# Latent attention: transposes of two tiles back to back in every second unit, values seven units behind

### Which function is being tuned?

```python
q_hk = (hidden_q @ Wq.T).reshape(b, s, H, K)
q_big = jnp.einsum('bshk,hkq->bshq', q_hk, w_kc_q)
q_r = jnp.einsum('bshq,hqr->bhsr', q_big, W_qr)
k_r = jnp.einsum('bld,hdr->bhlr', kv_rope, W_kr)
scores = jnp.einsum('bhsr,bhlr->bhsl', q_r, k_r)
attn = jax.nn.softmax(scores, axis=-1)
ctx_c = jnp.einsum('bhsl,bld->bhsd', attn, kv_rope)
ctx_lat = jnp.einsum('bhsd,hkd->bshk', ctx_c, w_kc_kv)
out = ctx_lat.reshape(b, s, H * K) @ Wo.T
```

### Which lines change?

The transposes of tiles j-4 and j-3 are both issued in unit j where j is even, and none where j is odd; ScalarE's high parts and VectorE's low parts of the two tiles move with them. The values product goes from six units behind to seven, and with it the split of its result (from j % 4 == 2 to 3). On VectorE the reciprocal of tile j is in unit j, behind maximum, low parts and the addition to the accumulator, where it was at the head of unit j+1; the addition stands ahead of it, the split of the values' result behind it. On the sync engine the first two loads of x for the next batch are issued at the head of the stage, and the wait for the stores of rows and columns goes from ahead of the first batch to ahead of its load of keys.

```diff
--- before.py
+++ after.py
@@ -1020,7 +1020,7 @@
 
 
     UNITS, HEADS, ITERS = 32, 8, B * H // 8
-    TURN_LAG, PV_LAG, OUT_LAG = 2, 6, 23
+    PV_LAG, OUT_LAG = 7, 23
     QUAD = 4
     with ExitStack() as ctx:
         sb, ps, _ = ring(ctx, nc)
@@ -1144,6 +1144,10 @@
                 return None
             return at
 
+        def turned_tiles(n, j):
+
+            return [at for lag in (4, 3) if j % 2 == 0 and (at := lagged(n, j, lag)) is not None]
+
         def next_pair(n, j):
 
             if j >= UNITS or (isinstance(n, int) and n == ITERS - 1 and j >= UNITS - 8):
@@ -1238,6 +1242,8 @@
             x2 = scr["x2"].rearrange("(b t p) c -> b t p c", b=B, p=P)
             x3 = x_out.rearrange("(b t p) c -> b t p c", b=B, p=P)
 
+            for t in range(2):
+                load_next(0, t)
             sp.sem_inc(kvT_loaded, 16)
             for s in range(2):
                 sp.sem_inc(w_loaded[s], 32)
@@ -1255,8 +1261,6 @@
                 sp.wait_ge(cols_lo, b + 1)
                 sp.dma_start(scr["kvT"][b], flat(cT[:, 2 + b])).then_inc(cols_stored, 16)
             sp.wait_ge(kr_stored, 16)
-            sp.wait_ge(rows_stored, 16 * (B - 1))
-            sp.wait_ge(cols_stored, 16 * (B - 1))
 
             def batch(b, first=False, last=False):
                 for p in range(HP):
@@ -1266,12 +1270,15 @@
                     if p == HP - 1 and not last:
 
                         sp.wait_ge(k_mm, HP * (b + 1))
+                        if first:
+                            sp.wait_ge(rows_stored, 16 * (B - 1))
+                            sp.wait_ge(cols_stored, 16 * (B - 1))
                         load_keys(b + 1)
                     if not (last and p >= HP - 2):
 
                         sp.wait_ge(q_mm, g + 1)
                         load_pair(p % 2, (p + 2) % HP)
-                    if not last and p % 4 < 2:
+                    if not last and p % 4 < 2 and not (first and p < 2):
                         load_next(b, p // 4 * 2 + p % 4)
                     if not last and p % 4 >= 2:
                         store_next(b, p // 4 * 2 + p % 4 - 2)
@@ -1384,9 +1391,9 @@
                         ins = pe.matmul(ps_s[:, j % 2, :], q_st[:, pair % 2, h, t * P:(t + 1) * P], k_st[:, pair % 2, h, x, :],
                                         start=(x == 0), stop=(x == 1))
                     ins.then_inc(s_mm, 1)
-                if (at := lagged(n, j, TURN_LAG)) is not None:
-                    pe.wait_ge(normed, u - TURN_LAG + 1)
-                    after(pe, pT_lo, u - TURN_LAG - 1)
+                for at in turned_tiles(n, j):
+                    pe.wait_ge(normed, UNITS * n + at + 1)
+                    after(pe, pT_lo, UNITS * n + at - 1)
                     for c in range(TPB):
                         ins = pe.transpose(ps_p[:, at % 2, c * P:(c + 1) * P], prob[:, at % 4, c * P:(c + 1) * P], ident[:])
                     ins.then_inc(turned, 1)
@@ -1492,8 +1499,8 @@
 
             def unit(n, j):
                 u = UNITS * n + j
-                if (at := lagged(n, j, TURN_LAG)) is not None:
-                    act.wait_ge(turned, u - TURN_LAG + 1)
+                for at in turned_tiles(n, j):
+                    act.wait_ge(turned, UNITS * n + at + 1)
                     g = HEADS * n + at // 4
                     if at % 4 == 0:
                         after(act, pv_mm, TPB * (g - 1))
@@ -1504,7 +1511,7 @@
                     after(act, turned, u - 3)
                     act.activation(prob[:, j % 4, :], ps_s[:, j % 2, :], ACT.Exp, bias=nmax[:, j % 4:j % 4 + 1],
                                    accum_out=rsum[:, j % 4:j % 4 + 1]).then_inc(exp_done, 1)
-                if j % 4 == 2 and (at := lagged(n, j, PV_LAG + 4)) is not None:
+                if j % 4 == 3 and (at := lagged(n, j, PV_LAG + 4)) is not None:
                     g = HEADS * n + at // 4
                     act.wait_ge(pv_mm, TPB * (g + 1))
 
@@ -1587,22 +1594,15 @@
 
             def unit(n, j):
                 u = UNITS * n + j
-                if (at := lagged(n, j, 1)) is not None:
-                    invert(n, at)
                 k, i = ahead(n, j)
                 if j < UNITS:
                     dve.wait_ge(s_mm, u + 1)
                     dve.tensor_reduce(nmax[:, j % 4:j % 4 + 1], ps_s[:, j % 2, :], AX_X, ALU.max, negate=True).then_inc(max_done, 1)
-                if (at := lagged(n, j, TURN_LAG)) is not None:
-                    dve.wait_ge(pT_hi, u - TURN_LAG + 1)
+                for at in turned_tiles(n, j):
+                    dve.wait_ge(pT_hi, UNITS * n + at + 1)
                     slot, cols = (at // 4) % 2, slice((at % 4) * P, (at % 4 + 1) * P)
                     dve.tensor_tensor(pT[:, slot, 1, :, cols], ps_p[:, at % 2, :].rearrange("p (c n) -> p c n", n=P),
                                       pT[:, slot, 0, :, cols].bitcast(F32), ALU.subtract).then_inc(pT_lo, 1)
-                if j % 4 == 2 and (at := lagged(n, j, PV_LAG + 4)) is not None:
-                    g = HEADS * n + at // 4
-                    dve.wait_ge(c_hi, g + 1)
-                    slot = (at // 4) % HEADS
-                    dve.tensor_tensor(cT[:, slot, 1, :], ps_c[:, (at // 4) % 2, :], cT[:, slot, 0, :].bitcast(F32), ALU.subtract).then_inc(c_lo, 1)
                 if j % 4 == 3 and (at := out_step(n, j - 1)) is not None:
                     quad, t, _ = at
                     q_index = UNITS // 16 * n + quad
@@ -1610,6 +1610,13 @@
                     dve.wait_ge(acc_loaded[t], 16 * (q_index // (H // QUAD) + 1))
                     dve.wait_ge(added, TPB * q_index + t) if not isinstance(n, int) or n or quad or t else None
                     dve.tensor_tensor(acc[:, t, :], ps_o[:], acc[:, t, :], ALU.add).then_inc(added, 1)
+                if j < UNITS:
+                    invert(n, j)
+                if j % 4 == 3 and (at := lagged(n, j, PV_LAG + 4)) is not None:
+                    g = HEADS * n + at // 4
+                    dve.wait_ge(c_hi, g + 1)
+                    slot = (at // 4) % HEADS
+                    dve.tensor_tensor(cT[:, slot, 1, :], ps_c[:, (at // 4) % 2, :], cT[:, slot, 0, :].bitcast(F32), ALU.subtract).then_inc(c_lo, 1)
                 if (np := next_pair(n, j)) is not None:
                     prepare(np[0], np[1], j % 8)
                 if isinstance(n, int) and n == ITERS - 1 and j >= UNITS:
```

### What does the profiler show before the change?

The page is one execution under the profiler, slowest core; times in us unless marked ns, Lnnn a source line. Parts: engine busy times, 40 slices in busy tenths (PEclk is TensorE's granted clock), DMA queues, the critical chain, the costliest instruction groups (busy, mean ns, idle before and its releaser), DMA issues. The chain is left out here.

```text
span 1265.1 us, 18091 instructions
## 1 busy us (share of the span) xinstructions
PE 1103.0 (87%) x5493; PEld 819.2 (65%) x5493; DVE 942.9 (75%) x1771; ACT 716.0 (57%) x1451; POOL 444.3 (35%) x410
## 2 busy tenths in 40 slices
PE   5556679988644899999999999999999999978998
PEld 1245444444232677878878788788877878757886
DVE  5889868999553767777777767777777677757874
ACT  4877886776532656565555655656555555622221
POOL 3642004665561434333333334333333343300000
PEclk9966779999766999999999999999999999998999
DMA  8546782010127362673743655554654564111101
GB/s 296 165 155 216 265 284 84 21 47 34 58 54 231 118 200 63 179 241 90 239 153 100 211 186 151 184 177 151 177 168 146 160 213 134 67 52 41 42 34 50
DMA packets 81891, 178.34 MB, mean 141 GB/s; under 512 B 9997, under 2 KB 33063, under 8 KB 81447
## 3 DMA queue, kind: packets, MB, share of 16 engines
q1 hardware_dynamic: 80071, 171.84, 43.3%
q0 software_dynamic: 1760, 5.77, 1.6%
HBM read 108.35 MB, written 34.62 MB: 113 GB/s over the span
## 5 line engine op out<-in xcount | busy, mean ns | idle before, releaser
L1328 POOL TENSOR_TENSOR l_prob<-l_prob,l_rinv 128x512 f32<-128x512 f32 x256 | 266.4, 1041 | 458.9 <-DVE l_rinv L1586 458.9
L1500 ACT ACTIVATE l_pT<-l_psp 128x512 fp32r<-128x512 f32 x256 | 153.5, 600 | 219.0 <-PE l_psp L1391 218.9
L1404 PE MATMUL l_psc<-l_pT,l_kv 128*128 128x512 f32 x768 | 240.6, 421 | 0.0
L1505 ACT ACTIVATE l_prob<-l_pss,l_nmax 128x512 f32<-128x512 f32 x256 | 175.7, 686 | 85.5 <-DVE l_nmax L1595 81.5
L1595 DVE TENSOR_REDUCE l_nmax<-l_pss 128x1 f32<-128x512 f32 x256 | 174.7, 683 | 57.6 <-PE l_pss L1384 55.1
L1599 DVE TENSOR_TENSOR l_pT<-l_psp,l_pT 128x512 fp32r<-128x512 f32 x256 | 176.4, 689 | 46.4 <-ACT l_pT L1500 44.7
L1418 PE MATMUL l_pso<-l_outw,l_cT 128*128 128x512 f32 x768 | 208.2, 394 | 3.1 <-DVE l_acc L1612 3.1
L1391 PE MATMUL l_psp<-ident,l_prob 128*128 128x128 f32 x1024 | 157.7, 277 | 24.1 <-POOL l_prob L1328 22.4
L1391 PEld LDWEIGHTS l_psp<-ident,l_prob 128*128 128x128 f32 x1024 | 123.3, 141 | 76.1 <-POOL l_prob L1328 47.4
L1418 PEld LDWEIGHTS l_pso<-l_outw,l_cT 128*128 128x128 f32 x768 | 143.0, 188 | 39.5 <-DVE l_acc L1612 5.6
L1384 PE MATMUL l_pss<-l_kst_or_e_vw,l_qst 128*128 128x512 f32 x512 | 163.6, 401 | 3.1 <-ACT l_prob L1505 3.1
(11 more groups left out here) (230 smaller groups left out, 1781.5 us busy)
## 6 DMA issues: line engine op xcount, KB each, us to landing
l_kst_or_e_vw<-l_kpair SPq DMA_DIRECT2D x128, 256.0 KB, 4.4
l_outw<-s_b SPq DMA_DIRECT2D x64, 512.0 KB, 6.6
l_aw<-s_a SPq DMA_DIRECT2D x32, 512.0 KB, 3.2
s_b<-w_bparts SPq DMA_DIRECT2D x16, 512.0 KB, 4.1
s_xT<-l_xTnext SPq DMA_DIRECT2D x12, 512.0 KB, 5.0
l_xT_or_e_uw<-s_xT SPq DMA_DIRECT2D x12, 512.0 KB, 4.9
w_outweights<-in_head_weights SPq DMA_DIRECT2D x16, 320.0 KB, 5.1
w_midweights<-in_head_weights SPq DMA_DIRECT2D x16, 288.0 KB, 4.6
```

The lines of the kernel that those rows point to most:

```text
L1328: pool.tensor_tensor(prob[:, j % 4, :], prob[:, j % 4, :], rinv[:, j % 4:j % 4 + 1].broadcast_to([P, S]), ALU.mult).then_inc(normed, 1)
L1404: ins = pe.matmul(ps_c[:, slot, :], kv[:, x, c, :], pT[:, slot, y, c, :], start=(c == 0 and m == 0), stop=(c == TPB - 1 and m == 2))
L1500: act.activation(pT[:, (at // 4) % 2, 0, :, (at % 4) * P:(at % 4 + 1) * P], ps_p[:, at % 2, :].rearrange("p (c n) -> p c n", n=P), ACT.Cop ...
L1505: act.activation(prob[:, j % 4, :], ps_s[:, j % 2, :], ACT.Exp, bias=nmax[:, j % 4:j % 4 + 1], accum_out=rsum[:, j % 4:j % 4 + 1]).then_in ...
```

### What were the times without the change?

| what | value |
|---|---|
| median of 3 runs | 1266.76 us (1266.54 to 1267.12) |
| the profiled execution | 1266.87 us, its span 1265.1 us |
| TensorE (PE) busy over the span | 1103.0 us, 87% |
| VectorE (DVE) busy | 942.9 us, 75% |
| ScalarE (ACT) busy | 716.0 us, 57% |
| GpSimd (POOL) busy | 444.3 us, 35% |
| stretch 600 to 700 us | PE 99.58, DVE 75.38, ACT 59.50, POOL 38.54 us busy, granted clock 1.00 |
| PE matmuls L1391, transposes of tiles | x1024 (four for each of 256 tiles), mean 277 ns |
| PE matmuls L1404, values | x768, mean 421 ns |
| PE matmuls L1418, output | x768, mean 394 ns |
| VectorE maximum L1595 / low part L1599 | x256 each, mean 683 / 689 ns |
| ScalarE high part L1500 / exponential L1505 | x256 each, mean 600 / 686 ns |

### What did the forecast say?

The prediction took TensorE to bound the attention, so only a shorter list or fewer hidden waits count. Its terms, 9 + 3 + 4 - 2 = 14 us less, gave about 1253 us, 1243 to 1262 in 8 of 10 cases.

### Faster or slower?

Faster: a run takes 1.0% less time than it did.

The changed kernel took 1253.03 us (median of four runs, 1251.97 to 1256.11) against 1266.65 us of the kernel before on the same chip: a ratio of 0.990, 95% interval 0.9879 to 0.9921, 13.6 us less. The spans of the two profiled executions are 1251.2 and 1265.1 us.

What follows compares the result with a forecast made beforehand.

Steps and rivals of the forecast that it cites:

- Nine us from paired transposes: On TensorE, the group right behind transposes pays about 0.07 us; pairing makes that 128 times instead of 256: 9 us less.
- Three us from shorter waits in the steady stretch: TensorE's transposes wait less for the normalized tile, through more lag and an earlier reciprocal: 3 us less in the steady stretch.
- less two for new ones: Charge of 2 us: little slack for a head's fourth tile's low part before values, and VectorE standing for the exponential.
- Four us from the first units: Early in the attention, shorter waits for the normalized tile, helped by the earlier loads: 4 us less.
- The strongest way to a slower kernel: Values 0.4 us late in 64 heads, scores 0.1 us in 256 units: about 1302 us; slower by over 0.2%: 0.08.

### Why the number was right and the reasons were mostly not

**The main cause of the measured gain** is that one wait in the first units of the attention went away. In the kernel before VectorE stood 13.4 us for x of the next batch, whose load the sync engine issued only behind the stores of keys and values and the wait for them; everything on VectorE behind it stood too, and TensorE with it for 13.2 us. With nothing but those two loads moved to the head of the stage, the kernel took 1253.88 us against 1263.95 (ratio 0.9919, 0.9893 to 0.9945), and with the moved wait for the stores as well 1252.63 against 1264.64 (0.9914). The whole change has 1253.03 against 1266.65 (0.9900, 0.9879 to 0.9921). With the loads put back and all the rest of the change kept, 1.3 us of gain were left (1263.38 against 1264.64). The Trainium skill, page "PSUM — Partial Sum Buffer", section "Engine vs sequencer instructions", says that VectorE's queue is strictly first in, first out; the trace agrees: the reciprocal started at 398.77 us, 1.02 us after the start of the awaited statistics, though its exponential had been done since 383.12 us.

**The forecast of 1253 us** was a sum of 9 us for fewer groups right behind transposes, 3 us for shorter waits in the steady stretch, 4 us for the first units, less 2 us for new waits. The total was right; of its terms none had its measured size.

- *Nine us from paired transposes: failed, it was zero.* The step read the distance from the start of four transposes to the next group, 0.36 us, as their cost, and the 0.07 us by which the next group was longer as a toll for following transposes. In truth the 0.07 us is the transposes' own: eight in a row took 0.79 us and not 0.72, and the group behind was long again. In every trace the transposes of a row start 0.109 us apart and the group behind starts 0.03 us after the last, so that one's time falls into it. With the two tiles' transposes pulled apart, on either side of the scores, the kernel took 1251.46 us (0.9904), the same as paired. Per transpose it is (0.79 + 0.09) / 8 = 0.11 us either way. Each transpose has weights of its own to load, and in the trace these loads, too, start 0.109 us apart (a single one is recorded with 0.14 us and overlaps the next). The Trainium skill, page "TensorE: Matmul & The Clock Gate", section "LDWEIGHTS (loading the stationary operand)", gives columns / 1.2 ns, which for 128 columns is 107 ns, an estimate by that page; the measured 109 ns from load to load agrees, the recorded 140 ns of a single one is longer. That the weight load is what bounds them was not tried by itself.
- *Three us from shorter waits in the steady stretch, less two for new ones: the net came out at 0.8 us, and both sizes were too small.* VectorE's new order, with the reciprocal earlier, does more than was said. With one tile's transposes in each unit, the loads and the new order on VectorE, the kernel took 1239.09 us (0.9799), 13.5 us below the loads alone, of which 9.0 us lie in 207 steady units (579.9 to 570.9). The full change has 579.0 us there. So the pairing with values seven behind gives back about 8 us in that stretch: the output product waits 0.33 us in one unit of 16 for a split that now comes a unit later, the values product 0.10 us on average in one of eight for the second tile's low part, the keys about 0.1 us in one of eight. Of these the prediction named only the values product's as its charge; the largest it did not name.
- *Four us from the first units: right in kind, mis-sized.* It was 14.5 us by the two traces, and 13.8 with the loads alone. The forecast had looked at waits of 1.84 us and not at the transposes' 22.4 us of waiting for GpSimd on the page before, of which the stretch from 480 us on held only 1.0: the rest had to be early.
- *The strongest way to a slower kernel* was that VectorE, standing for the exponential at the end of each unit, would delay the scores, and that paired copies would reach the values product 0.4 us late in each of 64 heads. The kernel with the new order and no pairs shows no cost of the first kind: it is the fastest of all. The second came in part: 0.10 us on average in one of eight units.

The sum came out right because 9 us that did not exist stood in for 10 us of early waiting that was not counted. What stays open is which of the two, the pairs or the seventh unit of lag with its later split, takes more of the 8 us: no run has one without the other. Set against the trace with no pairs, about 3.6 of the 8 us stand at the output product that waits for the split, about 2 at the values product and about 2 around the keys (estimates from the starts of the groups); with the two tiles' transposes pulled apart the output product waited as long, which points to the lag for this part. Some 2.6 of the 15.7 us between the profiled spans of the full change and of the one with no pairs lie ahead of the attention, where both have the same code.

### What carries over to other kernels?

When the page shows a wait of tens of us for a group and the steady stretch holds only one of them, look for the one long wait before pricing the small ones: two moved loads did here what the whole reordering did. Price a short group on TensorE by exchange, what the sequence takes with it and without it, since a distance between starts leaves part of its cost to the next group. And where an in-order engine feeds a chain through another engine, put the tiny instruction that releases it ahead of the long ones that nobody waits for; then check that a later stage was not moved closer to its own reader.

### What did the runs show that was not expected?

The reciprocal of 0.16 us, moved from the head of the next unit to its own unit, and the addition with it ahead of the split of the values' result, were worth 13.5 us (1252.63 to 1239.09 us), more than the 12.0 us of the loads. The two moves were not tried apart; what went away are the weight loads' waits for the product that the reciprocal releases, 18.5 us in the steady stretch. And an order of TensorE that was changed in every second unit left the steady stretch at 579.0 us where it was 579.8, because the old waits and the new ones are, to within 1 us in 580, of the same size: a stretch that does not move is no proof that nothing in it moved.
